# Mamba-2 block with a gated expert layer on one core: transposed inputs and B rows by VectorE and DRAM instead of TensorE, rounding copies moved to ScalarE

## The chip, the cores and the metric

The kernel runs on one core of a Trainium2 chip. The metric is the device time of one execution in microseconds (us). A core has TensorE for matmuls (PE in the profile, PEld for its weight loads), VectorE (DVE), ScalarE (ACT), GpSimd (POOL) and a queue of its own, SyncE (SP), which here only issues DMAs. Matmuls write PSUM, everything else works on SBUF or reads PSUM.

## What is computed

There are 8 batches of 2048 tokens with 256 channels. Cut to what matters:

```
mod = (silu(c) @ wmod).reshape(8, 6, 1, 256)        # sa, ca, ga, sb, cb, gb; ga, gb kept away from 0
h = layernorm(x) * (1 + ca) + sa
z, xBC, dt = split(h @ W_in)                        # 512, 768, 8 columns
xBC = silu(causal_conv4(xBC) + conv_b)
xs, B, C = split(xBC)                               # 512 = 8 heads x 64, 128, 128
dt = softplus(dt + dt_bias);  A = -exp(A_log)
y = ssd(xs, dt, A, B, C) + xs * D                   # scan over tokens; B, C shared by all heads
y = rmsnorm(y * silu(z)) * norm_w
x = x + ga * (y @ W_out)
h = layernorm(x) * (1 + cb) + sb
w = softmax(h @ gate_w + gate_b), under 0.1 set to 0, renormalised
x = x + gb * sum_e w[:, e] * (h @ expert_w[e] + expert_b[e])      # 8 experts
```

The kernel takes the scan in chunks of 128 tokens. In a chunk, y is the sum of an off-diagonal part, the state before the chunk read by C, and a diagonal part, (C B^T, masked and decayed, per head) times xs. The state is then decayed and the chunk's B^T xs is added.

## The kernel before

A tile is 128 tokens, and there are 128 tiles; four tiles are a group of 512 tokens (32 groups), two tiles a pair. Projections and convolution are done for a group with channels on the partitions: `feat` holds 6 blocks of 128 channels (4 of inputs, one of B, one of C) by 512 tokens. The scan, the output projection and the experts are done by tile.

Every step is a small function, such as `ydiag_`, that waits on semaphores, issues its instructions on one engine and counts up one semaphore. The order of the steps on each engine is written out by hand in long lists: a start, a loop over groups with the steps of some ten tiles interleaved, and an end. Each engine runs its list strictly in that order, so a step that waits holds back all that stands behind it. SP's list of DMAs works in the same way.

Matmuls on large operands are done in three passes, with both sides split into a rounded part (`_hi`) and the rest (`_lo`). The steps that matter here, by tile or group:

- `ft0` to `ft5` (PE): one block of 128 channels of the convolution's projection each, 12 matmuls; then `cacc` (ACT) and three taps (DVE, L1615), and a SiLU (ACT, L976) after every second block. With the last SiLU `feat` of the group is ready.
- `G_` (PE): C B^T of the tile into `py`, and B turned by a matmul with the identity (L2582); `gs_` (DVE) masks, and `bt_` (ACT, L1024) copies the turned B to SBUF.
- `xT_` (PE, L2591): four transposes of the inputs into `px`; `xt_` (ACT, L1049) copies them to SBUF as tokens by 512 channels.
- `yoff_` (PE): four matmuls into `px`, the same bank, after `xt_`. `y1_` (DVE) empties it.
- decay matrices `lm`: rows of cumulated decays go to DRAM (`put_cs`) and come back broadcast over the partitions (`load_L`); ACT (L1030, L1040) and `M_` (DVE, L1677, times `gs`) finish them. `load_E` brings `ebc` likewise.
- `ydiag_` (PE): 8 heads, each a matmul with 64 weight columns (`xt`) on `lm`, into `py`; even heads use the upper, odd ones the lower 64 partitions of the output. `y3_` (DVE, L1691) empties `py`.
- `xs_` (POOL) scales `xt`; `state_` (PE) multiplies `bt` by it into `px`; `S_` (DVE, L1705) adds it to the decayed state, which the next tile's `yoff_` reads.
- `z_`, `hT_`, `h2T_`, `mix`, `mix2`, `wout_` (12 matmuls of 256 columns), `wgT_`, `bias_`, and the experts `e0` to `e3_` (6 matmuls of 512 columns each) are the rest of PE's work. Experts trail the scan by six or more tiles. `xD0`, `xD1` (DVE, L1797) and `xA0`, `xA1` (ACT, L1113) empty the experts' two banks.
- `n_hi` (DVE, L1593) and `h2hi_` (DVE, L1747): copies that round the two normalised inputs, once per pair; the rest parts `n_lo` and `h2lo_` (POOL) follow.
- `use_table` loads an activation table on ACT (L929) where a step needs another one than the last.

`ex`, `x2` (9 buffers), `h2_hi` and `h2_lo` (3 each) are rings in SBUF.

Of the kernel before, what the change touches and what calls it, by code (L numbers as in the profile page):

```python
# [7 lines left out]
ALU = mybir.AluOpType  # L8
ACT = mybir.ActivationFunctionType
# [5 lines left out]
P = 128  # L15


def adaln_mamba_moe(nc, x_in, w_in, conv_w, conv_b, dt_bias, a_log, d_skip, norm_w, w_out,
# [26 lines left out]
    NX2 = 9  # L45
    NH2 = 3
# [8 lines left out]
    cs_dram = nc.dram_tensor("cs_rows", [NG, 2, T * NH * P], F32, kind="Internal").ap()  # L55
    x_tok = x_in.rearrange("b l d -> (b l) d")
    out_tok = out.rearrange("b l d -> (b l) d")

    with ExitStack() as ctx:  # L59
# [6 lines left out]
        def sem(name):  # L66
# [30 lines left out]
        bt = sb("bt", [P, 2, P])  # L97
        xt = sb("xt", [P, DI])
# [70 lines left out]
        s_E = sem("s_E")  # L169
        s_L = [sem("s_L0"), sem("s_L1")]  # L170
# [4 lines left out]
            "hT", "mix", "mix2", "ft", "z", "cs", "G", "xT", "yoff", "ydiag", "state", "wout", "h2T", "wgT", "bias", "expD", "expA", "gt",  # L175
            "n_h", "mixe", "cacc", "gzs", "silu", "u", "ln", "lndt", "e3", "csTe", "L", "Lx", "bt", "xt", "sq", "y_hi", "h2e", "gexp", "wTe",
            "biasE", "exA", "gtE",
            "n_st", "n_ag", "n_xn", "n_hi", "tapA", "tapB", "tapC", "mixr", "nabs", "w1", "dts", "cse", "es",
# [70 lines left out]
        def squares(j):  # L249
            return y4[:, 1] if j else ysq[:]  # L250

# [40 lines left out]
        def _(sp):  # L292
# [49 lines left out]

            do(load_xin, sp, 4)
            do(put_cs, sp, 0)
            do(load_E, sp, 0)
            do(load_xres, sp, 0)
            do(load_L, sp, 0)
            do(load_xres, sp, 1)
            do(load_L, sp, 1)
            do(load_E, sp, 1)  # L350
            do(load_xin, sp, 8)
            do(load_L, sp, 2)
            do(load_E, sp, 2)
            do(load_L, sp, 3)
            do(load_E, sp, 3)
            do(load_xres, sp, 3)
            do(load_xres, sp, 2)
            do(put_cs, sp, 4)
            do(load_L, sp, 4)
            do(load_L, sp, 5)  # L360
            do(load_E, sp, 4)
            do(load_E, sp, 5)
            do(load_xin, sp, 12)
            do(load_L, sp, 6)
            do(load_E, sp, 6)
            do(load_xres, sp, 4)
            do(load_L, sp, 7)
            do(load_xres, sp, 5)
            do(load_E, sp, 7)
            do(put_cs, sp, 8)  # L370
# [4 lines left out]
            do(load_E, sp, 8)  # L375
            do(load_E, sp, 9)
            do(load_L, sp, 10)
            do(load_xin, sp, 16)
            do(load_xres, sp, 8)

            for n in range(16, NTILE + 0, T):
                do(load_L, sp, n - 5)
                do(load_E, sp, n - 6)
                do(store, sp, n - 16)
                do(load_xres, sp, n - 7)
                do(store, sp, n - 15)
                do(store, sp, n - 14)
                do(load_E, sp, n - 5)
                do(put_cs, sp, n - 4)
                do(load_L, sp, n - 4)  # L390
                do(load_xres, sp, n - 6)
                do(load_E, sp, n - 4)
                do(load_L, sp, n - 3)
                do(load_xres, sp, n - 5)
                do(store, sp, n - 13)
                do(load_xres, sp, n - 4)
                do(load_xin, sp, n + 4, T)
                do(load_E, sp, n - 3)
                do(load_L, sp, n - 2)

            do(store, sp, NTILE - 16)
            do(load_E, sp, NTILE - 6)
            do(load_L, sp, NTILE - 5)
            do(load_xres, sp, NTILE - 7)
            do(load_E, sp, NTILE - 5)
            do(put_cs, sp, NTILE - 4)
            do(load_xres, sp, NTILE - 6)
            do(store, sp, NTILE - 15)
            do(load_E, sp, NTILE - 4)
            do(load_L, sp, NTILE - 3)  # L410
            do(store, sp, NTILE - 14)
            do(load_L, sp, NTILE - 4)
            do(store, sp, NTILE - 13)
            do(load_xres, sp, NTILE - 5)
            do(load_E, sp, NTILE - 3)
            do(load_L, sp, NTILE - 2)
            do(load_xres, sp, NTILE - 4)
            do(load_xres, sp, NTILE - 3)
            do(load_E, sp, NTILE - 2)
            do(load_L, sp, NTILE - 1)  # L420
            do(store, sp, NTILE - 12)
            do(store, sp, NTILE - 10)
            do(store, sp, NTILE - 11)
            do(load_xres, sp, NTILE - 2)
            do(load_E, sp, NTILE - 1)
            do(load_xres, sp, NTILE - 1)
            do(store, sp, NTILE - 3)
            do(store, sp, NTILE - 6)
            do(store, sp, NTILE - 4)
            do(store, sp, NTILE - 5)  # L430
            do(store, sp, NTILE - 2)
            do(store, sp, NTILE - 9)
            do(store, sp, NTILE - 7)
            do(store, sp, NTILE - 8)
# [6 lines left out]
        def _(pool):  # L441
# [59 lines left out]
            def xs_(pool, x):  # L501
                pool.wait_ge(S["xt"], x.n + 1)
# [3 lines left out]
                pool.tensor_tensor(xs[:], xt[:], spread(e3[:, x.q, 0, x.t], NH, HD), ALU.mult).then_inc(S["xs"], 1)  # L506
# [45 lines left out]
            def h2lo_(pool, x):  # L552
                pool.wait_ge(S["h2hi"], x.pair + 1)
                if x.pair >= NH2:
                    pool.wait_ge(S["expA"], 4 * (x.pair - NH2 + 1))
                pool.tensor_tensor(h2_lo[:, x.pair % NH2], h2f[:], h2_hi[:, x.pair % NH2].bitcast(F32),
                                   ALU.subtract).then_inc(S["h2lo"], 1)
# [37 lines left out]
            e_second(pool, 1)  # L595
            e_second(pool, 2)
            do(n_ve, pool, 4)
            do(n_rstd, pool, 4)
            do(halo, pool, 4)
            do(xd_, pool, 0)  # L600
            do(xs_, pool, 0)
            do(scd_, pool, 0)
            do(n_lo, pool, 4)
            do(y2_, pool, 0)
            do(xd_, pool, 1)
            do(n_lo, pool, 6)
            do(y2_, pool, 1)
            do(xs_, pool, 1)
            do(scd_, pool, 1)
            do(xd_, pool, 2)  # L610
            e_second(pool, 3)
            do(xs_, pool, 2)
            do(rs_, pool, 0)
            do(y2_, pool, 2)
            do(x2r_, pool, 0)
            do(xd_, pool, 3)
            do(n_ve, pool, 8)
            do(scd_, pool, 2)
            do(x2r_, pool, 1)
            do(n_rstd, pool, 8)  # L620
            do(y2_, pool, 3)
            do(xs_, pool, 3)
            do(ve2_, pool, 0)
            do(scd_, pool, 3)
            do(rstd2_, pool, 0)
            do(scd_, pool, 4)
            do(n_lo, pool, 8)
            do(h2lo_, pool, 0)
            do(xd_, pool, 4)
            do(rs_, pool, 2)  # L630
# [2494 lines left out]
```

## Time and profile before

| | |
|---|---|
| median of 3 runs | 2103.02 us (2099.47 to 2104.77) |
| profiled execution, its own time | 2102.47 us |
| span of its instructions | 2100.7 us |
| mean granted clock of TensorE | 0.993 of full speed |
| busy: PE, PEld | 2055.6 us (98%), 1759.5 us (84%) |
| busy: ACT, DVE, POOL | 1797.6 us (86%), 1751.8 us (83%), 1632.8 us (78%) |
| DMA | 160.94 MB in 152197 packets; main queue 24.0% of 16 engines |

The span runs from the first to the last instruction; 1.8 us of the execution's time lie around it. A busy share is an average over the start, 30 like stretches and the end. A PE instruction's own duration includes a modelled end that overlaps the next; the distance from start to start says what it takes. Times of a timeline are us from the span's start.

### The profile page before, as it was taken

What the parts mean: (1) busy time and instruction counts of PE and PEld (TensorE: products, weight loads), DVE (VectorE), ACT (ScalarE), POOL (GpSimd) and SP (SyncE); (2) the same over time, 40 slices, a digit from 0 to 9 for tenths busy, and PEclk for the clock granted to TensorE, in tenths of its full rate; (3) what the DMA queues carried; (4) which work ended last, traced back from release to release, by engine and by line L of the source; (5) the groups of instructions that cost most, each with busy time, mean ns of one, the idle gap of its engine ahead of it and who ended that gap; (6) DMA issues with size and microseconds to landing.
All of it is one profiled execution on the core that took longest, in us unless ns stands there. A gap on an engine that the chain in (4) does not pass through costs nothing. (4 is left out here: it accounts for less than half of the span.)

```text
span 2100.7 us, 49785 instructions
## 1 busy us (share of the span) xinstructions
PE 2055.6 (98%) x15714; PEld 1759.5 (84%) x15714; DVE 1751.8 (83%) x3813; ACT 1797.6 (86%) x4276; POOL 1632.8 (78%) x1753
## 2 busy tenths in 40 slices
PE   6899999999999999999999999999999999999998
PEld 5678888888888888888888888888888888888885
DVE  6888888888888888888888888888888888888873
ACT  5788898888988888988889988889988889988883
POOL 3567887778887788887778887788877778877787
PEclk9899999999999999999999999999999999999999
DMA  4222222221222221221222222222222222222210
GB/s 159 77 82 60 86 84 67 72 92 59 87 79 65 80 92 59 87 75 59 89 81 69 87 67 64 92 78 73 87 67 64 92 72 79 87 67 65 82 54 24
DMA packets 152197, 160.94 MB, mean 77 GB/s; under 512 B 15129, under 2 KB 134529, under 8 KB 151937
## 3 DMA queue, kind: packets, MB, share of 16 engines
q1 hardware_dynamic: 150160, 157.63, 24.0%
q8 instruction: 129, 2.11, 0.4%
q14 instruction: 132, 1.07, 0.2%
q10 hardware_dynamic: 1776, 0.12, 0.1%
HBM read 139.88 MB, written 17.83 MB: 75 GB/s over the span
## 5 line engine op out<-in xcount | busy, mean ns | idle before, releaser
L1615 DVE SCALAR_TENSOR_TENSOR feat<-pa,cw,feat 128x512 f32<-128x512 f32 x567 | 424.1, 748 | 59.9 <-ACT feat L967 49.6
L2471 PE MATMUL pe<-e_hi,h_hi 128*128 128x512 f32 x1024 | 457.9, 447 | 3.2 <-ACT ex L1113 1.9
L2471 PE MATMUL pe<-e_hi,h_lo 128*128 128x512 f32 x1024 | 402.2, 393 | 0.0
L2471 PE MATMUL pe<-e_lo,h_hi 128*128 128x512 f32 x1024 | 400.0, 391 | 0.0
L2471 PE MATMUL pa<-h_hi,w_hi 128*128 128x260 f32 x1260 | 370.5, 294 | 2.9 <-DVE feat L1615 2.6
L1030 ACT ACTIVATE lm<-lm,e3in 128x128 f32<-128x128 f32 x1024 | 322.3, 390 | 47.3 <-DMA lm<-cs_rows 47.2
L2471 PE MATMUL pa<-h_lo,w_hi 128*128 128x260 f32 x1260 | 355.5, 282 | 0.0
L2471 PE MATMUL pa<-h_hi,w_lo 128*128 128x260 f32 x1260 | 354.7, 281 | 0.0
L1040 ACT ACTIVATE lm<-lm,lndt 128x128 f32<-128x128 f32 x1024 | 325.8, 393 | 0.8
L561 POOL TENSOR_TENSOR ex<-ex 128x512 f32<-128x512 f32 x128 | 165.1, 1289 | 169.2 <-ACT ex L1113 169.1
L1797 DVE SCALAR_TENSOR_TENSOR eacc<-pe,wg,eacc 128x256 f32<-128x256 f32 x512 | 244.3, 477 | 33.4 <-PE pe L2471 19.0
L1113 ACT ACTIVATE ex<-pe,wg 128x256 f32<-128x256 f32 x512 | 212.1, 465 | 60.2 <-issue 41.6
L2471 PEld LDWEIGHTS pa<-h_hi,w_hi 128*128 128x128 f32 x1260 | 238.7, 189 | 22.7 <-DVE feat L1615 13.9
L929 ACT ACT_TABLE_LOAD x189 | 242.5, 1283 | 4.7 <-issue 1.3
L2471 PEld LDWEIGHTS pe<-e_hi,h_hi 128*128 128x128 f32 x1024 | 192.9, 188 | 58.6 <-issue 33.7
L2471 PEld LDWEIGHTS pa<-h_lo,w_hi 128*128 128x128 f32 x1260 | 239.0, 190 | 1.8 <-issue 0.2
L2471 PEld LDWEIGHTS pa<-h_hi,w_lo 128*128 128x128 f32 x1260 | 238.3, 189 | 0.0
L2471 PEld LDWEIGHTS pe<-e_lo,h_hi 128*128 128x128 f32 x1024 | 193.6, 189 | 45.7 <-issue 20.1
L2471 PEld LDWEIGHTS pe<-e_hi,h_lo 128*128 128x128 f32 x1024 | 192.1, 188 | 44.6
L506 POOL TENSOR_TENSOR xs<-xt,e 128x512 f32<-128x512 f32 x128 | 161.8, 1264 | 78.4 <-ACT xt L1049 78.3
L1677 DVE TENSOR_TENSOR lm<-lm,gs 128x1024 f32<-128x1024 f32 x128 | 184.3, 1440 | 3.7 <-ACT lm L1040 0.5
L522 POOL TENSOR_TENSOR state<-state,e 128x512 f32<-128x512 f32 x128 | 136.4, 1066 | 53.6 <-issue 50.7
(187 smaller groups left out, 5436.9 us busy)
## 6 DMA issues: line engine op xcount, KB each, us to landing
lm<-cs_rows SPq DMA_DIRECT2D x128, 512.0 KB, 4.4
ebc<-cs_rows SPq DMA_DIRECT2D x256, 128.0 KB, 3.7
xin<-_attn_hidden_states_dram SPq DMA_DIRECT2D x32, 512.0 KB, 4.1
xres<-_attn_hidden_states_dram SPq DMA_DIRECT2D x128, 128.0 KB, 3.3
out_dram<-x SPq DMA_DIRECT2D x128, 128.0 KB, 3.1
gz<-in_L_wmod_dram SPq DMA_DIRECT2D x2, 512.0 KB, 8.9
ex<-in_L_ffn_expert_w_dram SPq DMA_DIRECT2D x1, 1024.0 KB, 10.2
x<-in_L_ffn_expert_w_dram SPq DMA_DIRECT2D x1, 1024.0 KB, 12.3
```

Of the source, the lines that this page charges most:

```text
L506: pool.tensor_tensor(xs[:], xt[:], spread(e3[:, x.q, 0, x.t], NH, HD), ALU.mult).then_inc(S["xs"], 1)
L522: pool.tensor_tensor(state[:, x.j], state_before(x), spread(e3[:, x.q, 1, x.t], NH, HD), ALU.mult).then_inc(S["scd"], 1)
L561: pool.tensor_tensor(ex[:, x.j, 0:2], ex[:, x.j, 0:2], ex[:, x.j, 2:4], ALU.add).then_inc(S["exs"], 1)
L929: nc.scalar.preload_act_table_set(name)
L1030: last = act.activation(lm[:, x.j, h], lm[:, x.j, h], ACT.Relu, scale=-1.0, bias=e3in[:, x.q, 0, x.t, h:h + 1])
L1040: last = act.activation(lm[:, x.j, h], lm[:, x.j, h], ACT.Exp, scale=-1.0, bias=lndt[:, x.q, x.t, h:h + 1])
L1113: last = act.activation(ex[:, x.j, 2 * i + e], pe_[:, 1, e * DM:(e + 1) * DM], ACT.Copy, scale=wg[:, x.q, x.t, c:c + 1])
L1615: dve.scalar_tensor_tensor(out=acc, in0=proj_bank(x, i)[:, :, 1 + j:1 + j + HT], scalar=cw[:, f, j:j + 1], in1=acc, op0=ALU.mult, op1=ALU. ...
L1677: dve.tensor_tensor(lm[:, x.j], lm[:, x.j], rep(gs[:], NH, P), ALU.mult).then_inc(S["M"], 1)
L1797: dve.scalar_tensor_tensor(out=eacc[:, x.t], in0=pe_[:, 0, e * DM:(e + 1) * DM], scalar=wg[:, x.q, x.t, c:c + 1], in1=eacc[:, x.t], op0=AL ...
L2471: return pe.matmul(o, lhsT=l, rhs=r, start=start, stop=stop, skip_group_check=True)
```

## The change

The five transposes per tile leave PE. A new step `xbT_` (DVE) turns the five blocks of `feat` (inputs and B) of a tile in 32 by 32 squares into one buffer `xbT`. SP then writes that to DRAM in blocks of 32 words so that the squares land in their turned places (`put_xb`, four DMAs, one for 32 partitions each), waits until they have landed, and reads the whole back as tokens by 640 channels (`get_xb`, one DMA into one of two buffers `xb`). `xs_`, `ydiag_` and `state_` read `xb`; `xt_` and `bt_` go, and `yoff_` no longer waits for a copy. There is one `xbT`, so `xbT_` of a tile waits until the four writes of the tile before have landed.

`n_hi` and `h2hi_` move from DVE to ACT. `ydiag_` issues two matmuls of 32 weight columns for each head instead of one of 64, so that the outputs go to four groups of 32 partitions. `x2` has 8 buffers instead of 9, `h2_hi` and `h2_lo` 2 instead of 3. The lists of all engines are written in a new order; on ACT the SiLUs and exponentials stand so that 131 table loads are issued instead of 189.

```diff
-    NX2 = 9
-    NH2 = 3
+    NX2 = 8
+    NH2 = 2
+    XB = 5
...
+            def put_xb(sp, x):
+                sp.wait_ge(S["xbT"], x.n + 1)
+                if x.n >= 2:
+                    sp.wait_ge(s_xb[x.j], 16 * x.pair)
+                rows = xb_dram[x.j].rearrange("(c i) f (q j) -> q i f c j", i=32, j=32)
+                for q in range(4):
+                    src = xbT[32 * q:32 * (q + 1)].rearrange("p f (c j) -> p f c j", j=32)
+                    with nc.allow_non_contiguous_dma(reason="blocks of 32 words"):
+                        sp.dma_start(rows[q], src).then_inc(s_put, 16)
+
+            def get_xb(sp, x):
+                sp.wait_ge(s_put, 64 * (x.n + 1))
+                if x.n >= 2:
+                    sp.wait_ge(S["xs"], x.n - 1)
+                    sp.wait_ge(S["ydiag"], x.n - 1)
+                    sp.wait_ge(S["state"], x.n - 1)
+                sp.dma_start(xb[:, x.j], xb_dram[x.j]).then_inc(s_xb[x.j], 16)
...
+            def xbT_(dve, x):
+                dve.wait_ge(S["silu"], 3 * (x.g + 1))
+                if x.n >= 1:
+                    dve.wait_ge(s_put, 64 * x.n)
+                dve.transpose(xbT[:], feat[:, x.q, 0:XB, x.tok]).then_inc(S["xbT"], 1)
...
-            def n_hi(dve, x):
+            def n_hi(act, x):
...
-                dve.tensor_copy(h_hi[:, x.q, :, LEAD + x.t * P:LEAD + (x.t + 2) * P], hf[:]).then_inc(S["n_hi"], 1)
+                act.activation(h_hi[:, x.q, :, LEAD + x.t * P:LEAD + (x.t + 2) * P], hf[:], ACT.Copy).then_inc(S["n_hi"], 1)
...
-                act.activation(xt[:], px[:, 0], ACT.Copy).then_inc(S["xt"], 1)
...
-                pe.transpose(py[:, 0, P:2 * P], feat[:, x.q, XT, x.tok], ident[:]).then_inc(S["G"], 1)
...
             def ydiag_(pe, x):
                 pe.wait_ge(S["M"], x.n + 1)
-                pe.wait_ge(S["xt"], x.n + 1)
-                pe.wait_ge(S["bt"], x.n + 1)
+                pe.wait_ge(s_xb[x.j], 16 * (x.pair + 1))
                 for h in range(NH):
-                    half = slice(h % 2 * HD, (h % 2 + 1) * HD)
-                    last = mm_(py[half, 0, h // 2 * P:(h // 2 + 1) * P], xt[:, h * HD:(h + 1) * HD], lm[:, x.j, h], True, True)
+                    for c in range(0, HD, 32):
+                        part = slice(h % 2 * HD + c, h % 2 * HD + c + 32)
+                        last = mm_(py[part, 0, h // 2 * P:(h // 2 + 1) * P], x_of_tokens(x)[:, h * HD + c:h * HD + c + 32], lm[:, x.j, h], True, True)
                 last.then_inc(S["ydiag"], 1)
```

On PE, at `G_` of a tile in the middle of the kernel, the order before has the two kinds of transposes (with `ident`) right behind it, and experts behind them:

```order
L2471 MATMUL py<-feat 128x128
L2582 MATMUL py<-ident,feat 128x128
L2591 MATMUL px<-ident,feat 128x128 x4
L2471 MATMUL pe<-e_hi,h_hi 128x512
L2471 MATMUL pe<-e_lo,h_hi 128x512
L2471 MATMUL pe<-e_hi,h_lo 128x512
```

In the change the same place, `G_` of the second tile of a group, is followed by `yoff_` at once; ahead of it stand experts, behind it `z_`:

```order
L2527 MATMUL pe<-e_hi,h_lo 128x512
L2527 MATMUL py<-feat 128x128
L2527 MATMUL px<-feat,state 128x128 x4
L2527 MATMUL pa<-h_hi,w_hi 128x256
L2527 MATMUL pa<-h_lo,w_hi 128x256
```

The transposes are gone, and `yoff_` has moved up to `G_`.

On DVE, behind the last tap of a group (L1615, first row), the order before has:

```order
L1615 SCALAR_TENSOR_TENSOR feat<-pa,cw,feat 128x512
L1703 MEMSET state 128x512
L1797 SCALAR_TENSOR_TENSOR eacc<-pe,wg,eacc 128x256 x2
L1672 TENSOR_TENSOR gs<-py,tri 128x128
L1677 TENSOR_TENSOR lm<-lm,gs 128x1024
L1606 TENSOR_TENSOR mo<-pd,badd 128x48
L1723 SCALAR_TENSOR_TENSOR x<-pd,rs,gates 128x256 x2
L1686 TENSOR_TENSOR y<-px,ebc 128x512
```

In the change the three first `xbT_` of a group stand there. This is from the first of them to the second:

```order
L1655 STREAM_TRANSPOSE xbT<-feat 128x640
L1668 TENSOR_TENSOR mo<-pd,badd 128x48
L1853 SCALAR_TENSOR_TENSOR eacc<-pe,wg,eacc 128x256 x2
L1785 SCALAR_TENSOR_TENSOR x<-pd,rs,gates 128x256 x2
L1748 TENSOR_TENSOR y<-px,ebc 128x512
L1655 STREAM_TRANSPOSE xbT<-feat 128x640
```

and from there to the third and what it stands ahead of (`y3_` and `S_` of the group's first tile):

```order
L1853 SCALAR_TENSOR_TENSOR eacc<-pe,wg,eacc 128x256 x2
L1790 BN_STATS st<-x 128x6
L1734 TENSOR_TENSOR gs<-py,tri 128x128
L1739 TENSOR_TENSOR lm<-lm,gs 128x1024
L1638 BN_STATS st<-xin 128x6
L1796 BN_AGGR mv<-st 128x2
L1655 STREAM_TRANSPOSE xbT<-feat 128x640
L1753 TENSOR_TENSOR y<-py,y 128x512
L1767 TENSOR_TENSOR state<-px,state 128x512
```

`gs_` and `M_` of the group's first tile have moved behind two of the new steps, `y3_` and `S_` behind three.

On SP, the DMAs before around `put_cs` of a group are these:

```order
L341 DMA out_dram<-x 128x256 x2
L331 DMA ebc<-cs_rows 64x4x128 x2
L314 DMA cs_rows<-rows 32x2x128
L323 DMA lm<-cs_rows 128x1024
L337 DMA xres<-in_L_attn_hidden_states_dram 128x256
L331 DMA ebc<-cs_rows 64x4x128 x2
```

The stretch of the change in which the first three tiles of a group are put and got is:

```order
L358 DMA xb_rows<-xbT 160x4x32 x4
L366 DMA xb<-xb_rows 128x640
L317 DMA xin<-in_L_attn_hidden_states_dram 128x4x256
L358 DMA xb_rows<-xbT 160x4x32 x4
L330 DMA lm<-cs_rows 128x1024
L338 DMA ebc<-cs_rows 64x4x128 x2
L366 DMA xb<-xb_rows 128x640
L358 DMA xb_rows<-xbT 160x4x32 x4
L348 DMA out_dram<-x 128x256
```

Five DMAs per tile have come in; the first `get_xb` and the load of `xin` stand ahead of the second tile's writes. The group's fourth tile is put later, and its `get_xb` stands right behind `put_cs`.

## Rows read from the trace of the kernel before

**Rows 1.** Busy time of PE, PEld, DVE, ACT, POOL, 300 to 1900 us.

```profile
300.00:1900.00 1600.00, 1597.45 (x12356) 1375.16 (x12355) 1368.90 (x2978) 1413.23 (x3371) 1285.70 (x1365) 1.00 0.25 78
```

**Rows 2.** Timeline of PE: start us, us, what it is, how many.

```profile
1000.12 0.27 PE L2582 MATMUL py<-ident,feat 128*128 128x128 f32 x1
...
1000.90 0.39 PE L2471 MATMUL pe<-e_lo,h_hi 128*128 128x512 f32 x1
1001.13 0.40 PE L2471 MATMUL pe<-e_hi,h_lo 128*128 128x512 f32 x1
```

**Rows 3.** Timeline of PE a little later: single steps, start to start.

```profile
1002.05 1.05 PE L2471 MATMUL px<-feat,state 128*128 128x128 f32 x8
1002.86 0.36 PE L2471 MATMUL pa<-h_hi,w_hi 128*128 128x256 f32 x1
...
1005.86 1.09 PE L2471 MATMUL py<-lm,xt 128*64 128x128 f32 x16
1006.88 0.50 PE L2471 MATMUL pe<-e_hi,h_hi 128*128 128x512 f32 x1
...
1008.38 0.28 PE L2471 MATMUL pd<-wo_hi,y_hi 128*128 128x256 f32 x1
...
1009.81 0.28 PE L2471 MATMUL pa<-h_hi,w_hi 128*128 128x260 f32 x1
...
1011.67 1.02 PE L2471 MATMUL px<-xs,bt 128*128 128x512 f32 x2
...
1012.76 0.40 PE L2471 MATMUL pe<-e_lo,h_hi 128*128 128x512 f32 x1
...
1014.00 0.43 PE L2471 MATMUL pd<-hf,wdt 128*32 128x128 f32 x8
...
1015.01 0.66 PE L2591 MATMUL px<-ident,feat 128*128 128x128 f32 x4
```

**Rows 4.** Groups of instructions from 300 to 1900 us: count, busy, mean ns.

```profile
L929 ACT ACT_TABLE_LOAD x151 | 193.7, 1283 | 2.7
L1062 ACT ACTIVATE y_hi<-y 128x512 fp32r<-128x512 f32 x102 | 63.7, 625 | 0.6
...
L1615 DVE SCALAR_TENSOR_TENSOR feat<-pa,cw,feat 128x512 f32<-128x512 f32 x451 | 337.5, 748 | 46.7 <-ACT feat L967 38.4
L1797 DVE SCALAR_TENSOR_TENSOR eacc<-pe,wg,eacc 128x256 f32<-128x256 f32 x405 | 193.1, 477 | 10.4 <-PE pe L2471 0.3
L1677 DVE TENSOR_TENSOR lm<-lm,gs 128x1024 f32<-128x1024 f32 x101 | 146.5, 1451 | 2.8 <-issue 0.2
L1691 DVE TENSOR_TENSOR y<-py,y 128x512 f32<-128x512 f32 x102 | 70.2, 688 | 15.2 <-POOL y L527 14.8 <-issue 0.2
L1593 DVE CAST h_hi<-hf 128x512 fp32r<-128x512 f32 x51 | 33.9, 665 | 0.0
L1747 DVE CAST h_hi<-h2f 128x512 fp32r<-128x512 f32 x50 | 21.0, 419 | 0.0
```

**Rows 5.** Timelines of PE, DVE and ACT behind a group's last block of channels.

```profile
1047.92 0.28 PE L2471 MATMUL pa<-h_hi,w_lo 128*128 128x260 f32 x1
1051.33 0.74 DVE L1615 SCALAR_TENSOR_TENSOR feat<-pa,cw,feat 128x512 f32<-128x512 f32 x1
1053.51 1.05 ACT L976 ACTIVATE feat<-feat 128x1024 f32<-128x1024 f32 x1
```

**Rows 6.** DMA issues: count, KB each, median us to landing; the main queue.

```profile
lm<-cs_rows SPq DMA_DIRECT2D x128, 512.0 KB, 4.4
out_dram<-x SPq DMA_DIRECT2D x128, 128.0 KB, 3.1
cs_rows<-rows SPq DMA_DIRECT2D x32, 32.0 KB, 1.5
q1 hardware_dynamic: 150160, 157.63, 24.0%
```

**Rows 7.** Timeline of SP's issues: start us, us, how many.

```profile
1022.25 1.24 SPq L331 DMA_DIRECT2D ebc<-cs_rows  x2
```

More of the change, by code:

```diff
@@ L2587, in xT_ @@
                 pe.wait_ge(S["silu"], 3 * (x.g + 1))
-                if x.n >= 1:
-                    pe.wait_ge(S["S"], x.n)
-                for f in range(XT):
-                    last = pe.transpose(px[:, 0, f * P:(f + 1) * P], feat[:, x.q, f, x.tok], ident[:])
-                last.then_inc(S["xT"], 1)
-            def yoff_(pe, x):
-                pe.wait_ge(S["xt"], x.n + 1)
                 if x.n >= 1:
@@ L2775, in _ @@
-            do(state_, pe, 3)
-            do(ft5, pe, 4)
-            do(h2T_, pe, 0)
+            do(z_, pe, 4)
+            do(yoff_, pe, 4)
+            do_mix(mix, pe, 2)
             do(wout_, pe, 3)
-            do_mix(mix, pe, 2)
-            do(z_, pe, 4)
-            do(xT_, pe, 4)
             do_mix(mix2, pe, 2)
+            do(z_, pe, 6)
+            do(ydiag_, pe, 4)
+            do(G_, pe, 5)
+            do(state_, pe, 4)
             do(hT_, pe, 10)
-            do(yoff_, pe, 4)
@@ L2819, in _ @@
+            do(ft5, pe, 8)
             do(wout_, pe, 6)
[L2820 to L2824 removed]
+            do(h2T_, pe, 4)
             do(e2, pe, 1)
             do(wout_, pe, 7)
[L2827 to L2834 removed]
@@ L2919, in _ @@
-                do(e3_, pe, n - 13)
-                do_mix(mix, pe, n - 8)
-                do(xT_, pe, n - 6)
+            do(e0, pe, NTILE - 18)
+            do_mix(mix, pe, NTILE - 14)
+            do(G_, pe, NTILE - 12)
+            do(yoff_, pe, NTILE - 12)
+            do_mix(mix2, pe, NTILE - 14)
+            do(e1, pe, NTILE - 18)
+            do(e2, pe, NTILE - 18)
+            do(e3_, pe, NTILE - 18)
+            do(hT_, pe, NTILE - 6)
+            do(z_, pe, NTILE - 12)
+            do(e0, pe, NTILE - 17)
@@ new lines, in _ @@
+            do(ydiag_, pe, NTILE - 12)
+            do(state_, pe, NTILE - 12)
+            do(e1, pe, NTILE - 17)
+            do(G_, pe, NTILE - 11)
+            do(yoff_, pe, NTILE - 11)
+            do(z_, pe, NTILE - 10)
+            do(e3_, pe, NTILE - 17)
+            do(ydiag_, pe, NTILE - 11)
+            do(wout_, pe, NTILE - 12)
+            do(e2, pe, NTILE - 17)
+            do(h2T_, pe, NTILE - 14)
+            do(ft0, pe, NTILE - 8)
+            do(state_, pe, NTILE - 11)
+            do_mix(mix, pe, NTILE - 12)
```

2021 lines of the change are left out of this document (1000 added, 1021 removed).

## Prediction, written before the result was known

> **What bounds the kernel now.** I read first the busy time by stretch. From 300 to 1900 us PE is busy for 1597 of 1600 us, while ACT has 88%, DVE 86% and POOL 80% [rows 1]. A busy PE can hide stalls in stretched matmuls, so the second view is the timeline of PE, from start to start: a pass of 512 columns follows the next after 0.23 us again and again [rows 2, 3], with no hole between steps. So PE's work itself sets the time, and the copy `y_hi`, one per tile, gives the pace: 102 in 1600 us, 15.7 us per tile or 62.8 per group [rows 4]. What PE no longer does is a gain, as long as nothing new makes it wait. ACT and DVE have 7 to 9 us of idle time per group; that is the cover for all that is added there.
>
> **What is removed from PE.** The B transpose starts at 1000.12, the four input transposes follow, then experts. The second expert pass starts at 1000.90, so the first stood at 0.23 before it, at 1000.67 [rows 2]: five transposes take 0.55 us. For 128 tiles that is 70.4 us, 2.2 us per group. Nothing takes their place on PE.
>
> `ydiag_` becomes 16 matmuls of 32 weight columns instead of 8 of 64. Before, its 16 records take 1.02 us including the change of the array's shape (1005.86 to 1006.88) [rows 3]. `mix` is the nearest row for four groups of 32 columns: its 8 + 8 + 16 records take 1.01 us (1014.00 to 1015.01). So 32 records in four groups cost what 16 cost in two: nothing gained, nothing lost. If only two went at a time, it would cost 0.87 us more per tile, 111 us in all; `mix` speaks against that.
>
> **ACT.** Copies that round are added, two `n_hi` and two `h2hi_` per group, at the price of `y_hi`, 0.63 us: 2.5 us. Two table loads of 1.28 us per group go (189 to 131 in all): 2.6 us [rows 4]. That alone pays for it, and `xt_` and `bt_` go on top. ACT gets looser. Cost on the path: nothing.
>
> **DVE.** The two pairs of rounding copies go: 2 x 0.67 + 2 x 0.42 = 2.2 us per group. Four transposes of 640 columns come. The trace has none. A bound below is the copy of 0.42 us for 512 columns, 0.52 for 640; above, the whole product of 1024 columns, 1.45 us [rows 4]. The tap steps are nearest in size: 0.75 for 512 and, in the same form, 0.48 for 256 columns, so 0.27 per 256 more and 0.88 us for 640. I take 0.88: 3.5 us per group, 1.3 more than goes. DVE then stands at 55 of some 61 us. No bound by itself, but tight.
>
> The Trainium skill (Vector Engine (DVE) Microarchitecture Reference, section 3.8) says that the 32 by 32 transpose keeps up one element per cycle and lane. With the 0.96 GHz of its front page (Trainium Kernel Development and Optimization, NeuronCore Architecture) that is an estimate of 0.67 us; by it the sum below would lose its stall and come to some 2035 us. No run here shows it yet.
>
> **The way through DRAM.** This is the new chain, and I work it out for the first tile of a group, where `feat` has just become ready. Zero is the start of the last `ft5` matmul. The last tap ends at 4.15 (1051.33 + 0.74 against 1047.92) and the SiLU takes 1.05 [rows 5]; before, a table load and another SiLU stand between, in the new order they don't. `feat` is ready at 5.2, the first `xbT_` done at 6.1.
>
> P is the time from there until the four writes have landed. Two issues of `ebc` take 1.24 us, 0.62 each [rows 7]; three of them go ahead of the last write: 1.9 us. That one lands after 1.5 us, as the write of `cs_rows`, or 3.1, as a store of the output [rows 6]. P is 3.4 to 5.0 by these. For the first tile I take 4.1. For the second, P2, I take 4.7, since `get_xb` and the load of `xin` are issued just ahead of it and share its queue. Bounds far out: if issuing cost nothing, 1.5. If each 128-byte piece cost as much as the mean packet of now, 24.0% x 2100.7 x 16 / 150160 = 0.054 us, 160 pieces on each of 16 engines take 8.6 us, and P is 10.1.
>
> DVE is held: the second `xbT_` waits for the first tile's writes and ends at 7.0 + P1. Then come two expert steps (0.95), statistics and `gs_` (at most 0.48 and 0.24, by columns), and `M_` (1.45) [rows 4]: `M_` ends at 10.1 + P1. The third `xbT_` ends at 7.9 + P1 + P2, and then `y3_` and `S_`, 0.69 each: `S_` ends at 9.3 + P1 + P2.
>
> When does PE want them? Between zero and `ydiag_` of that tile stand, in the new order: rest of `ft5` 0.12, `wout_` 1.43, `h2T_` 0.44 (four transposes), experts 1.38, `mix` 1.01, `G_` 0.2, `yoff_` 0.81, `mix2` 0.2, three experts 4.14, `hT_` 0.44, `z_` with the change of shape 3.00, experts 1.38: 14.5 us [rows 2, 3]. So P1 may be 4.4 before `ydiag_` waits for `M_`. `get_xb`, if it lands like the larger `lm` after 4.4 [rows 6], is there at 14.6: also on the edge. Then `ydiag_` 1.02, the state 0.86 (1011.67 to 1012.76 less a pass), experts 1.38, `G_` 0.2 [rows 3]: `yoff_` of the second tile stands at 18.0 and waits for `S_` if P1 + P2 is over 8.7. Mine is 8.8.
>
> So the chain just fits, or just does not. The landings in the trace scatter by about 1 us. An early one gives PE nothing back, a late one stalls it, so I price the edge at 0.5 us per group, 16 us. Each us more of P costs 2 us per group, 64 us in all, since two writes lie one behind the other on DVE. The third tile's `get_xb` has 5 us to spare, and the fourth `xbT_` comes 9 us behind the third.
>
> **SP.** Per group 16 writes and 4 loads, some 12 us of issuing, in a queue that mostly waits. What is queued behind a waiting `get_xb` is the next `lm` and `ebc`; their users are 10 us off.
>
> **Smaller rings.** With two `h2` buffers, `h2hi_` of a pair waits for the experts of the pair before the last. The last pair's eight expert steps, 8 x 1.38 = 11 us of PE, cover it. Eight `x2` instead of nine have a store of 3.1 us to wait for and a tile's 15 us of room. Nothing.
>
> **Sum.** 2102.5 (the profiled execution, 0.5 below the median) - 70.4 + 16 = 2048 us.
>
> **Rivals.**
> (a) The forecast: PE keeps most of the 2.2 us per group. Stalls of 0 to 1.3 us give 2032 to 2074. Chance 0.62.
> (b) The writes land late, and DVE, held by them, becomes PE's wait: slower. It decides at P1 + P2 = 8.7 + 2.2 = 10.9, 5.5 each. At 6 each the stall is 3.3 per group, 1.1 more than is saved: 2102 + 35 = 2137. At 10.1 each it would be near 2400. For it: 2560 pieces of 128 bytes per tile, a kind of write that this trace lacks, and a single `xbT`. Against: issue and landing rows that give 3.4 to 5.0. Chance 0.17. The Trainium skill (DMA: Bandwidth & Descriptors, Specifications) has a rule that speaks for it: pieces under 512 bytes are written by read-modify-write, below line rate. No run here shows what that costs.
> (c) The transpose costs like the 1024-column product, 1.45 us. Three of them lie ahead of `S_`: 1.7 us later, so with the 0.1 that is late anyway and the same edge some 2.1 of 2.2 us are lost: 2099, no change. Partly so, 2080 to 2096. Chance 0.12.
> (d) P of about 5 each: stall 1.3 to 2.0, 2074 to 2096. Chance 0.09.
>
> **Chances.** A measurement of this kernel tells 0.3% (6 us) from no change. Faster: 0.62 + 0.09 + half of (c) = 0.77. Same: the other half, 0.06. Slower: 0.17. The range reaches from 2026 (no stall, and 6 us less in the start, whose PE has idle time) to 2110 (P near 5.6); below it lie 0.03, above it 0.15. The forecast's own range is 2032 to 2074.
>
> **What would show it.** Right: no transposes by `ident` of `feat` on PE, `ydiag_` still at about 1.0 us, 131 table loads, DVE transposes near 0.9 us, `xb_rows` landing under 3 us, and PE's waits short, for `M_`, `xb` or `state` at the start of a group. Wrong: long waits of DVE for `xb_rows` ahead of `xbT_`, with PE waiting behind DVE; `ydiag_` near 1.9 us; DVE over 95%.

## The result, and the profile after

The kernel became slower: 2148.88 us (median of 4 runs, 2145.46 to 2150.78) against 2103.89 us before (4 runs beside it), a ratio of 1.0216, 95% interval 1.0196 to 1.0236. The forecast was 2048 us, its range 2026 to 2110. The profiled execution has a span of 2149.1 us.

First the stretch from 300 to 1900 us (busy time of PE, PEld, DVE, ACT, POOL; then the granted clock, the DMA share, GB/s). It answers to [rows 1]:

```profile
300.00:1900.00 1600.00, 1556.95 (x13359) 1298.72 (x13359) 1369.13 (x2956) 1337.06 (x3188) 1270.43 (x1354) 1.00 0.45 117
```

PE was busy for all but 2.6 of 1600 us; now it idles for 43. No other engine got near its limit. So PE waits, as it did not before. Where? I cut the span at a mark that both kernels have, the four products by `dA_pad` at the start of `cs_`: the fourth group's starts at 207.0 us before and 221.6 after, the last group's at 1980.9 and 2008.3. Stretches of before:

```profile
0.00:207.00 207.00, 177.22 (x1315) 149.07 (x1315) 161.71 (x362) 159.93 (x375) 122.37 (x143) 0.94 0.30 96
207.00:1980.90 1773.90, 1770.06 (x13707) 1523.38 (x13706) 1516.51 (x3298) 1566.20 (x3732) 1418.28 (x1507) 1.00 0.25 76
1980.90:2100.70 119.80, 108.36 (x696) 87.02 (x694) 73.60 (x155) 71.49 (x169) 92.18 (x104) 0.99 0.16 51
```

The same of after:

```profile
0.00:221.60 221.60, 179.82 (x1437) 148.90 (x1438) 165.94 (x363) 159.72 (x365) 117.79 (x139) 0.90 0.45 123
221.60:2008.30 1786.70, 1740.44 (x14940) 1451.40 (x14940) 1529.41 (x3295) 1494.44 (x3564) 1417.80 (x1509) 1.00 0.45 117
2008.30:2149.10 140.80, 114.59 (x749) 88.83 (x747) 74.72 (x157) 68.74 (x163) 94.02 (x105) 0.92 0.23 62
```

The start is 14.6 us longer, the 28 groups of the middle 12.8, the end 21.0. By the forecast each group was to be 1.7 us shorter (2.2 less, 0.5 of stall). So the middle missed by 12.8 + 28 x 1.7 = 60 us, and start and end, with the other four groups, by 35.6 + 4 x 1.7 = 42. These are two questions. The middle has two parts as well: PE's idle time grew from 3.8 to 46.3 us, and its busy time fell by 29.6 us (1770.1 to 1740.4), where 28 x 2.2 = 61.6 were to go.

Groups of instructions from 300 to 1900 us (count, busy, mean ns, idle time before them), beside [rows 4]:

```profile
L1020 ACT ACT_TABLE_LOAD x100 | 128.3, 1283 | 1.8
L1655 DVE STREAM_TRANSPOSE xbT<-feat 128x640 f32<-128x640 f32 x100 | 83.2, 832 | 54.6 <-DMA xb_rows<-xbT 54.6
L1048 ACT ACTIVATE h_hi<-h2f 128x512 fp32r<-128x512 f32 x50 | 31.2, 623 | 0.0
L1041 ACT ACTIVATE h_hi<-hf 128x512 fp32r<-128x512 f32 x50 | 30.9, 619 | 0.0
```

The prices are as forecast. The 54.6 us of idle time of DVE ahead of the turn are new, and what ended them is a write that landed. Who waits for DVE, says the list of PE's waits in the same stretch (us, times, longest):

```profile
PE py L2527 <- DVE y L1753: 23.3, 24, 2.7
PE pd L2527 <- ACT y L1149: 11.8, 19, 0.6
PE pa L2527 <- ACT rows L1124: 4.5, 25, 0.3
```

L1753 is `y3_`; `G_` of the next tile waits for it, once per group. One such place, first on SP (issues: start us, us, how many):

```profile
1009.58 2.65 SPq L358 DMA_DIRECT2D xb_rows<-xbT  x4
1013.87 0.33 SPq L366 DMA_DIRECT2D xb<-xb_rows  x1
1014.69 0.39 SPq L317 DMA_DIRECT2D xin<-_attn_hidden_states_dram  x1
1015.18 3.86 SPq L358 DMA_DIRECT2D xb_rows<-xbT  x4
```

then on DVE (in brackets the idle time before it and what ended it):

```profile
1008.72 0.83 DVE L1655 STREAM_TRANSPOSE xbT<-feat 128x640 f32<-128x640 f32 x1
...
1013.95 0.84 DVE L1655 STREAM_TRANSPOSE xbT<-feat 128x640 f32<-128x640 f32 x1 [0.39 <-DMA xb_rows<-xbT]
...
1019.27 0.43 DVE L1638 BATCH_NORM_STATS2 st<-xin 128x6 f32<-128x256 f32 x1 [0.97 <-DMA xin<-_attn_hidden_states_dram]
...
1021.25 0.84 DVE L1655 STREAM_TRANSPOSE xbT<-feat 128x640 f32<-128x640 f32 x1 [1.47 <-DMA xb_rows<-xbT]
1022.01 0.65 DVE L1753 TENSOR_TENSOR y<-py,y 128x512 f32<-128x512 f32 x1
1022.59 0.67 DVE L1767 TENSOR_TENSOR state<-px,state 128x512 f32<-128x512 f32 x1
```

and on PE:

```profile
1018.81 1.08 PE L2527 MATMUL py<-lm,xb 128*32 128x128 f32 x32
...
1022.81 0.46 PE L2527 MATMUL py<-feat 128*128 128x128 f32 x2 [0.48 <-DVE y L1753]
```

`ydiag_` is done at 1019.8, so `y3_` could run. It stands behind the third turn, and that waits for the second tile's four writes until 1021.2 (before it, the statistics `n_st` wait 0.97 us for the late tokens). The first tile's writes are issued in 2.65 us; the second's, behind the read `get_xb` and the load of `xin`, take 3.86. From the end of a turn to its last landing it is 4.3 us for the first tile and 6.7 for the second (medians over 22 groups, issue and landing of each write).

DMA issues of the stretch (count, KB each, median us to landing), and the main queue of the whole execution, beside [rows 6]:

```profile
xb_rows<-xbT SPq DMA_DIRECT2D x400, 80.0 KB, 3.0
xb<-xb_rows SPq DMA_DIRECT2D x100, 320.0 KB, 3.0
...
q1 hardware_dynamic: 504464, 241.55, 43.0%
```

### The profile page after: what moved, and what is told of

It reads as the page before. It is cut to its first block and busy times, and to the rows that moved or that the text cites. A ratio compares the mean times of both kernels' runs of the same rounds, so it can differ in the third digit from the quotient of the medians.

```text
span 2149.1 us, 53180 instructions
## 1 busy us (share of the span) xinstructions
PE 2034.8 (95%) x17122; PEld 1689.1 (79%) x17122; DVE 1770.1 (82%) x3813; ACT 1722.9 (80%) x4090; POOL 1629.6 (76%) x1753
## 5 line engine op out<-in xcount | busy, mean ns | idle before, releaser
L2527 PE MATMUL pe<-e_hi,h_hi 128*128 128x512 f32 x1024 | 433.3, 423 | 13.0 <-ACT ex L1206 7.4
L2527 PE MATMUL pa<-h_hi,w_hi 128*128 128x260 f32 x1260 | 384.9, 305 | 14.8 <-DVE feat L1677 5.7
L617 POOL TENSOR_TENSOR y<-y,xd 128x512 f32<-128x512 f32 x128 | 187.8, 1467 | 185.5 <-DVE y L1748 182.2
L652 POOL TENSOR_TENSOR ex<-ex 128x512 f32<-128x512 f32 x128 | 175.1, 1368 | 172.5 <-ACT ex L1206 172.5
L1074 ACT ACTIVATE feat<-pa,cb,cw 128x512 f32<-128x512 f32 x189 | 146.2, 773 | 133.6 <-PE pa L2527 133.5
L596 POOL TENSOR_TENSOR xs<-xb,e 128x512 f32<-128x512 f32 x128 | 163.3, 1275 | 33.1 <-PE px L2527 20.1
L1739 DVE TENSOR_TENSOR lm<-lm,gs 128x1024 f32<-128x1024 f32 x128 | 171.3, 1338 | 11.7 <-ACT lm L1140 11.4
```

Of the source, the lines that this page charges most:

```text
L596: pool.tensor_tensor(xs[:], x_of_tokens(x), spread(e3[:, x.q, 0, x.t], NH, HD), ALU.mult).then_inc(S["xs"], 1)
L617: pool.tensor_tensor(y4[:, x.j], y4[:, x.j], xd[:], ALU.add).then_inc(S["y2"], 1)
L652: pool.tensor_tensor(ex[:, x.j, 0:2], ex[:, x.j, 0:2], ex[:, x.j, 2:4], ALU.add).then_inc(S["exs"], 1)
L1074: act.activation(feat[:, x.q, f].rearrange("p (a n) -> p a n", a=2), proj_bank(x, i)[:, :, HALO:HALO + HT], ACT.Identity, bias=cb[:, f:f + ...
L1739: dve.tensor_tensor(lm[:, x.j], lm[:, x.j], rep(gs[:], NH, P), ALU.mult).then_inc(S["M"], 1)
L2527: return pe.matmul(o, lhsT=l, rhs=r, start=start, stop=stop, skip_group_check=True)
```

## The experiments

Each was timed against the kernel before. Start, middle and end are cut in its profiled execution at the same mark as above.

| kernel | median us | ratio to before, interval | start | middle | end |
|---|---|---|---|---|---|
| before | 2103.89 | 1 | 207.0 | 1774.0 | 119.8 |
| changed | 2148.88 | 1.0216 (1.0196 to 1.0236) | 221.6 | 1786.7 | 140.7 |
| e1 whole rows | 2106.07 | 1.001 (0.9997 to 1.0023) | 219.1 | 1745.9 | 140.9 |
| e2 y3 first | 2112.5 | 1.0044 (1.0027 to 1.0061) | 223.1 | 1749.0 | 138.7 |
| e3 y3 first, `xin` later | 2119.96 | 1.0077 (1.0059 to 1.0096) | 227.8 | 1756.6 | 137.9 |
| e4 two parts, old order | 2180.11 | 1.0358 (1.0338 to 1.0378) | 216.2 | 1842.6 | 121.6 |
| e5 four groups, old order | 2098.38 | 0.9997 (0.9981 to 1.0013) | 211.0 | 1771.0 | 120.1 |
| e6 e1 with e2 | 2105.71 | 1.0015 (1.0003 to 1.0028) | 221.1 | 1743.9 | 137.3 |
| e7 e2, squares, expert step | 2131.75 | 1.0137 (1.0117 to 1.0158) | 223.8 | 1766.2 | 136.2 |
| e8 tail: last pair's rounding | 2149.81 | 1.0232 (1.0201 to 1.0263) | 223.4 | 1786.1 | 138.8 |
| e9 e2, squares | 2113.51 | 1.0047 (1.003 to 1.0063) | 225.2 | 1754.5 | 138.8 |
| e10 tail: additions | 2151.55 | 1.0237 (1.0218 to 1.0256) | 224.7 | 1785.9 | 134.9 |
| e11 e9, e10, first read | 2109.82 | 1.0037 (1.0023 to 1.0051) | 221.1 | 1747.6 | 134.6 |
| e12 old order of the end | 2141.08 | 1.0182 (1.0149 to 1.0214) | 223.1 | 1788.5 | 129.9 |
| e13 e2, e12, first read | 2101.7 | 0.9993 (0.9978 to 1.0008) | 221.3 | 1750.6 | 130.0 |
| e14 `xin` later alone | 2128.24 | 1.0127 (1.0101 to 1.0154) | 224.7 | 1762.4 | 138.0 |
| e15 e13, start moved | 2101.29 | 1.0 (0.9984 to 1.0015) | 218.7 | 1746.7 | 130.1 |

### The middle: late writes

**e1.** One write of whole rows; the kernel leaves out the exchange of blocks between the partitions, so it does not compute the block's result:

```diff
-                for q in range(4):
-                    src = xbT[32 * q:32 * (q + 1)].rearrange("p f (c j) -> p f c j", j=32)
...
-                        sp.dma_start(rows[q], src).then_inc(s_put, 16)
+                sp.dma_start(xb_dram[x.j], xbT[:]).then_inc(s_put, 16)
```

> The changed kernel with one write of whole rows (2560 bytes for each partition) in place of four writes of 32-word pieces; the blocks are then not exchanged between the partitions, so that part of the transpose is left out, everything else stays. Late-writes theory (the second and third turn of a group wait for the four writes before them, and y3, S and M queue behind them on VectorE): a write then lands about 3 us after the turn in place of 4.3 and 6.4, the waits of the turns fall from 2.1 to under 0.7 us per group, and most of the 2.6 us of stalls per group in the middle go: 2065 to 2090 us. New-order theory (start, end and the order itself cost, whatever the writes do): 2135 to 2150 us.

43 us come back, nearly all of it in the middle (40.8). That is 16 us short of the range of the late-writes theory: not all of the 2.6 us of stall per group were this wait. The middle is still 1745.9 - (1774.0 - 61.6) = 33.5 us above what the forecast would make it without any stall, 1.2 per group; 15 of these are idle time of PE (18.8 against 3.8), and 18.6 are busy time that did not go (1727.1, so 43.0 less than before). The turn waits less and `y3_` hardly at all (DVE's and PE's waits, 300 to 1900 us):

```profile
DVE xbT L1651 <- DMA xb_rows<-xbT: 11.2, 26, 1.7
...
PE pd L2523 <- ACT y L1145: 12.4, 20, 0.6
PE pa L2523 <- ACT rows L1120: 4.4, 25, 0.3
PE py L2523 <- DVE y L1749: 0.4, 1, 0.4
```

**e2.** One step moved, in the loop and behind it:

```diff
-                do(xbT_, dve, n - 6)
                 do(y3_, dve, n - 8)
                 do(S_, dve, n - 8)
+                do(xbT_, dve, n - 6)
```

> The changed kernel with one step moved on VectorE: the third turn of a group stands behind y3 and S of the tile before the last, not ahead of them. Late-writes theory: PE waits for y3 once per group (23.3 us in 25 groups) because y3 stands behind a turn that waits; that goes, 0.9 us times 32 groups, so about 2115 to 2130 us. If something else holds y3, or another wait takes its place: 2140 to 2155 us.

36 us come back, more than expected, though the writes are as late as before (4.3 and 6.7 us). PE's waits from 300 to 1900 us:

```profile
PE pd L2527 <- ACT y L1149: 13.8, 20, 1.1
PE pa L2527 <- ACT rows L1124: 4.5, 25, 0.3
```

**e6.** Both edits together, again without the exchange of blocks.

> The changed kernel with both: whole rows in one write (the exchange of blocks left out, as in the first experiment) and y3 and S ahead of the third turn. Late-writes theory: both take away one and the same wait, so they do not add up: 2095 to 2108 us, near the first experiment's 2106 us. If the writes cost by something else too (their traffic, the queue's time), the sum of both gains: 2065 to 2075 us.

2105.71, as the first alone. The two take away one and the same wait: the writes cost by holding `y3_` behind the turn. Against e2 alone it is 6.8 us less, so all else that the small writes do, their traffic and SP's time, comes to no more than that.

**e14.** What makes the second write late? This kernel puts the load of `xin` behind it, and on DVE the first statistics that need it behind `S_` (not shown); `get_xb` stays ahead of the write, and the third turn ahead of `y3_`:

```diff
-                do(load_xin, sp, n)
                 do(put_xb, sp, n - 7)
+                do(load_xin, sp, n)
```

> The changed kernel with the load of the next group's tokens behind the second write of a group on SP's queue and their first statistics behind S on VectorE; the third turn still stands ahead of y3 and S. Queue theory: the second write then lands 4.3 us after its turn in place of 6.7, as when this was moved together with y3; the two writes come to 8.6 us in place of 11.0, under the 8.7 at which the prediction let S and y3 be in time, so most of the 38 us of the middle go: 2112 to 2125 us. If the length of the second write does not decide: 2140 to 2155 us.

The issue of the second write and of the third, in this kernel:

```profile
1004.97 0.33 SPq L366 DMA_DIRECT2D xb<-xb_rows  x1
1005.92 2.64 SPq L358 DMA_DIRECT2D xb_rows<-xbT  x4
1008.60 0.63 SPq L317 DMA_DIRECT2D xin<-_attn_hidden_states_dram  x1
...
1013.56 3.61 SPq L358 DMA_DIRECT2D xb_rows<-xbT  x4
```

Four issues take 2.64 us again, and the second write lands after 4.3 us in place of 6.7, though `get_xb` still stands right ahead of it. So it was the load of `xin` that made it late, and not that read. PE's wait for `y3_` is gone from its list, and the middle gets 24 us shorter; the whole gains a little less than expected. The load does not vanish: now the third write, behind `lm`, `ebc` and `get_xb`, lands after 8.7 us, and `ydiag_` waits for rows at times (`py <- DMA xb<-xb_rows`, 3.9 us in 7 times). So the stall needed both, the late write and the place of `y3_`: of the 41 us that e1 gives back in the middle, the one gives 24 and the other 38.

**e3.** The same move on SP together with `y3_` and `S_` first.

> As the last one, and the load of the next group's tokens is issued behind the second write of a group, not ahead of it, with the first statistics of those tokens behind the third turn. Late-writes theory with the queue as its cause: the second write lands at about 4.4 us in place of 6.4 us after its turn, the third turn waits for nothing, 2100 to 2125 us. If the queue's order does not matter: as the last one within 5 us.

The write lands after 4.3 us and the third turn waits for nothing, yet the time is 7.5 us longer than with `y3_` first alone. With `y3_` out of the way a shorter write had little to give, and the later token load has a cost of its own, 7.6 us of the middle. Part of it shows in PE's waits from 300 to 1900 us: 3.6 us for `xb` and 2.2 for `h_lo`, 0.4 in all for these in e2. The same move in e14 so gave back its 24 us in spite of such a cost.

**e9 and e7.** The next wait in PE's list is for the squares. e9 moves them:

```diff
-                do(ca0, act, n - 4)
                 do(sq_, act, n - 7)
+                do(ca0, act, n - 4)
```

> The changed kernel with y3 and S ahead of the third turn, and on ScalarE the squares of a tile ahead of the first tap of the next group; TensorE's own order is left as it is. If the wait for the squares (13.8 us in 26 groups with the first step alone) is paid in full: 2112 less 32 times 0.5, so 2093 to 2100 us, and the 19 us that the run before last lost were those of the expert step put ahead of the fourth feature step. If the squares' place was what lost them: 2125 to 2135 us.

e7, run before it, had in addition an expert step put where PE waits for the rows of `cs_`:

```diff
-                do(ft3, pe, n - 8)
                 do(e1, pe, n - 15)
+                do(ft3, pe, n - 8)
```

> The changed kernel with y3 and S ahead of the third turn, and two more steps moved: on ScalarE the squares of a tile ahead of the first tap of the next group, and on TensorE one expert step ahead of the fourth feature step, where TensorE waits for the copies of the cumulative sums. If the middle's remaining loss is these two waits (0.6 and 0.34 us per group): 30 us less than with the first step alone, 2080 to 2090 us, faster than before. If other waits follow in their place: 2100 to 2115 us.

The wait for squares goes (3.5 us are left in e9), and the time stays at 2113.5: neither of my two numbers. Others appear in its place (for `qs` and the gate, 4.6 and 3.5 us). e7 lost 18 us more, by the expert step: `ft3` comes later, its taps too, and PE waits for them:

```profile
PE pa L2527 <- DVE feat L1677: 25.3, 25, 1.0
```

### The other parts, in the old order

**e4 and e5.** The kernel before with the four column groups and the copies on ACT, each `n_hi` and `h2hi_` right behind the step that writes its source, and then with the column groups alone.

```diff
+                    for c in range(0, HD, 32):
+                        part = slice(h % 2 * HD + c, h % 2 * HD + c + 32)
```

> The kernel before, in its own order, with two parts of the change: the diagonal product in four column groups, and both rounding copies on ScalarE (right behind the step that writes their source). The transposes stay on TensorE, the rings stay long. If these parts cost nothing by themselves: 2095 to 2115 us, as before. If the copies on ScalarE hold up its other work: over 2115 us, and that share of the loss is not the transposes'.

> The kernel before with the diagonal product in four column groups and nothing else. The prediction held it at nothing (each step about 1.0 us either way): 2095 to 2110 us, and then the 78 us that the two parts cost in the old order are those of the rounding copies on ScalarE. If the four groups cost: up to 2180 us.

The column groups cost nothing (2098.38 us). The copies cost the whole 78 us. PE's largest wait in e4 from 300 to 1900 us is for DVE's taps:

```profile
PE pa L2471 <- DVE feat L1645: 29.5, 25, 1.2
```

How the copies come to hold the taps is not shown: the taps wait for ACT's first tap step for 17.3 us there, and for 38.4 before [rows 4]. ACT has 189 table loads in all in e4, as before, and 131 in the changed kernel. The loads that were to pay for the copies go only with the new order.

### Start and end

**e8 and e10.** At the end PE waits for ACT, and its clock falls. The changed kernel (PE busy, granted clock, DMA share, GB/s):

```profile
2048.00:2092.00 44.00, 38.94 (x312) 1.00 0.23 67
2092.00:2096.00 4.00, 0.87 (x4) 0.85 0.05 16
2096.00:2100.00 4.00, 3.96 (x9) 0.50 0.05 17
```

From the start of one product to the next it is 3.5 us here (2092.5 to 2096.0), 3.2 of them idle; behind that the clock stands at 0.50, the lower of its two levels, and the next twelve products of 512 columns take 427 ns from start to start in place of 227. ACT's `xA0` waits there for `out_` of the tile seven from the end, which GpSimd has put behind work of later tiles. e8 moves the last pair's rounding copy and remainder forward (the lower piece, on GpSimd); e10 also the upper, and the like for the tile five from the end:

```diff
+            do(out_, pool, NTILE - 7)
             do(rs_, pool, NTILE - 2)
...
-            do(out_, pool, NTILE - 7)
             do(exb_, pool, NTILE - 6)
...
+            do(h2lo_, pool, NTILE - 2)
             do(exs_, pool, NTILE - 4)
...
-            do(h2lo_, pool, NTILE - 2)
```

> The changed kernel with only the tail touched: the last pair's rounding copy and its remainder (h2_hi, h2_lo) stand ahead of the experts of the tile before the last pair, in place of behind them. If the short ring and its place in the order make the end long: the 3.1 us that TensorE waits at the end go, and some of its lower clock: 2140 to 2146 us. If the end is long for the order of TensorE's own steps: 2147 to 2150 us.

> The changed kernel with the tail of GpSimd's list mended: the last addition of the tiles 7 and 5 from the end stands right behind its product, ahead of the first sum of a later tile and of the rounding remainder, and the last pair's rounding ahead of the experts, as in the tail run. Order-of-the-tail theory: TensorE waits 3.5 us for ScalarE, which waits for that addition, and runs its next 12 products at 427 ns in place of 227 ns after it; both go, 5 to 10 us: 2139 to 2145 us. If another wait takes its place: 2146 to 2152 us.

Neither changed the time by what can be measured, though in the profile of e10 the end is 5.8 us shorter and PE's longest idle time for `xA0` falls from 3.2 to 1.3 us; one for the gate, 1.2 in the changed kernel, has become 3.4. The rounding of the last pair is not what makes the end long.

**e12.** The last steps of four engines in the order of before, 305 lines; the turns behind `S_` of two tiles earlier. On GpSimd, for one:

```diff
-            do(exs_, pool, NTILE - 10)
-            do(xs_, pool, NTILE - 4)
-            do(xd_, pool, NTILE - 3)
...
+            do(xs_, pool, NTILE - 4)
...
+            do(exs_, pool, NTILE - 10)
```

> The changed kernel with the last steps of four engines (79 of TensorE, 61 of ScalarE, 84 of VectorE, 81 of GpSimd, from the experts of the tenth tile from the end on) sorted into the order in which the kernel before has them; the turns stand behind S of two tiles before. Order theory of the end: the end falls from 140.7 us toward the 119.8 us of before, 2128 to 2138 us. If the end is long because of the short ring or the way through DRAM, not the order: 2145 to 2155 us.

The time falls by 7.8 us in the median (one of the four runs took 2151.19); the end by 10.8, half of its 21. It now reads (busy PE, PEld, DVE, ACT, POOL, clock, ...):

```profile
2011.50:2141.50 130.00, 108.14 (x750) 84.47 (x748) 74.75 (x157) 71.01 (x165) 92.36 (x105) 0.97 0.25 68
```

PE's busy time is that of before again (108.4 there, 114.6 in the changed kernel): some 6 us are gone, with a granted clock of 0.97 in place of 0.92. PE still idles for 21.9 us, against 11.4 before.

**e11, e13, e15.** Combinations. e11 has `y3_` first, the squares, the tail of e10 and, at the start, the first `get_xb` ahead of two loads:

```diff
+            do(get_xb, sp, 0)
             do(load_L, sp, 1)
             do(load_xres, sp, 1)
-            do(get_xb, sp, 0)
```

> All that helps so far in one: y3 and S ahead of the third turn, the squares ahead of the tap, the tail of the last run, and at the start the first read of transposed rows ahead of two loads that wait. If the gains add up: 2112 less 16 for the squares, 5 for the tail, 2 for the start, so 2085 to 2095 us, faster than before. If they hide each other: 2098 to 2112 us.

2109.82 us, 2.7 less than with `y3_` first alone. The squares and the tail had given nothing by themselves (e9, e10), so this says little on whether gains add up.

e13 has `y3_` first, the old end, and that read:

> The same end, with y3 and S ahead of the third turn in the middle and the first read of transposed rows ahead of two loads that wait. If the two gains add up: 2112 less 15 to 20, so 2090 to 2100 us, a little faster than before. If the end's order gives nothing: 2107 to 2115 us.

e15 is e13 with four steps of the start moved, among them

```diff
+            do(dts_, dve, 4)
             do(tA2, dve, 4)
...
-            do(dts_, dve, 4)
```

> The last kernel (y3 and S first, old order of the end) with four steps of the start moved: the sums for the decays of the second group ahead of three taps on VectorE, one tap of that group ahead of decays on ScalarE and ahead of a normalisation on VectorE, and the read of the sixth tile's transposed rows ahead of two loads. Order theory of the start: three waits of TensorE there (3.2, 4.7 and 4.1 us) get shorter, 4 to 7 us less: 2094 to 2098 us, faster than before. If the start is long because of the way through DRAM itself or the load on ScalarE: 2100 to 2104 us.

e13 is 11 us faster than e2 and as fast as the kernel before; so the order of the middle and that of the end add up, about. e15 is no faster than e13; its start came out 2.6 us shorter in the profile, about what the starts scatter among the kernels in which the start was left alone (219.1 to 227.8). No version beat the kernel before by what can be measured.

## Why the prediction was wrong

**Right.** The five transposes are gone from PE, and `ydiag_` in four column groups is neutral, as `mix` suggested (e5; its 32 records take 1.01 us from start to start). The copies cost 0.62 us on ACT for a forecast of 0.63, and 131 table loads came. The turn takes 0.83 us for a forecast of 0.88. The estimate of 0.67 us from the Trainium skill (Vector Engine (DVE) Microarchitecture Reference, section 3.8) is a fifth too low; the measurement decides. The first write took 4.3 us for a forecast of 4.1, and `get_xb` lands after 3.0, earlier than the 4.4 of `lm` that I set for it.

**The step that failed** is "For the second, P2, I take 4.7, since `get_xb` and the load of `xin` are issued just ahead of it and share its queue". It prices the delay at 0.6 us; it is 2.4, and P2 is 6.7. The load of `xin` makes it, and `get_xb` does not (e14). The sum P1 + P2 is then 11.0 in place of 8.8, just over the 10.9 at which the prediction's rival (b), late writes that hold DVE, turns to slower; it had a chance of 0.17. The runs bear the condition out: with the sum at 8.6 or 7.7, PE's wait for `y3_` from 300 to 1900 us is gone or 0.4 us; at 11.0 it is 23.3.

| kernel | P1 | P2 | sum (in time up to 8.7) | middle us |
|---|---|---|---|---|
| changed | 4.3 | 6.7 | 11.0 | 1786.7 |
| e14 | 4.3 | 4.3 | 8.6 | 1762.4 |
| e1 | 2.2 | 5.5 | 7.7 | 1745.9 |
| e2, `y3_` not behind the turn | 4.3 | 6.7 | 11.0 | 1749.0 |

The size it gets wrong: at 11.0 the formula gives 2.3 us of stall per group, 64 in the 28 groups, and what can be had back by making the writes short is 41 (e1). PE meets the wait one step earlier than I said, at `G_`, which waits for `y3_`; I followed `S_` and `yoff_` alone.

The prediction set the small pieces beside a rule of the Trainium skill (DMA: Bandwidth & Descriptors, Specifications): writes under 512 bytes go by read-modify-write, below line rate. By the two rows of the queue, the 354304 packets that were added took (43.0% x 2149.1 - 24.0% x 2100.7) x 16 / 354304 = 0.019 us each and carry 83.9 MB, 237 bytes in the mean: 12.5 bytes per ns. Those of before had 0.054 us for 1050 bytes, 19.5 per ns. Fewer bytes per ns for the smaller packets agree with "below line rate"; that the writes go by read-modify-write no run here shows. The far bound, at 0.054 us for a piece, was far off: a piece took 0.019. That whole rows land after 2.2 us and the pieces after 4.3 is for the most part the issuing: the first three of the four writes take 2.0 us.

**The second failed step** is a term that the sum does not have: it holds the start and the end at what they were (the range allows for 6 us less in the start, and for nothing more). The change brought a new order, and I costed the steps it moved in the middle of a group and not those where the pipeline fills and drains. They cost 35.6 us more than before. At the end half of the 21.0 is the order of the steps (e12), a part of it with the lower clock behind PE's waits. The rest of the end is not settled: the short rings and the path through DRAM were not taken away there. The start was only read, and moved a little by e15: from 60 to 222 us PE waits for

```profile
PE pa L2527 <- DVE feat L1677: 5.7, 3, 4.3
PE py L2527 <- DMA xb<-xb_rows: 4.6, 2, 3.1
PE pd L2527 <- ACT y L1149: 3.5, 4, 2.4
PE px L2527 <- POOL xs L596: 2.8, 1, 2.8
```

The second and fourth of these lie on the way through DRAM, which nothing covers there; before, no such wait exists. With whole rows in one write (e1) the start is 219.1 us, so the length of the writes is not what makes it long; what it would cost without the way through DRAM was not measured.

**A third term was too large.** It is "five transposes take 0.55 us", 2.2 per group, with nothing in their place. The transposes did go, but with the writes short (e1) PE's busy time in the middle falls by 43.0 us, 1.5 per group. Whether the other 0.7 went into dearer changes from step to step in the new order, or are waits hidden within busy time, is not settled.

**ACT.** "Cost on the path: nothing" was not tested in the changed kernel's order, where PE waits 11.8 us from 300 to 1900 us for ACT's squares, against 1.0 before. In the old order the same copies cost 78 us (e4), though ACT had idle time.

**What stays open.** With `y3_` first, or the writes short, the middle is 25 to 30 us shorter than before, and 61.6 were to be saved. In e2, PE idles for 19.5 of 1600 us against 2.6 before, 18.3 of them named in its list (squares and rows); taking out the squares' wait alone gave nothing (e9). The rest is PE's busy time, as said above. A turn with two buffers, which should shorten the waits on DVE, was not tried, nor the new order with the rounding copies on DVE.

## What to carry to other kernels

Where one buffer is turned, written and turned again, add up every write in its chain, with what stands ahead of it in its queue: a large transfer just issued can delay the next by more than its own issue (here a 512 KB load, issued in 0.4 us, a write by 2.4). Ask of an in-order engine what stands behind the instruction that will wait; here moving one step two places gave back 36 of 45 us. Cost a new order at the start and the end as well, where no other work covers a longer chain.

## What the runs showed of the hardware

Four writes of 640 pieces each are issued in 2.65 us on a free queue, 0.64 each, and in 2.64 us just behind the 320 KB read of `get_xb` (e14). Behind the 512 KB load of `xin`, or behind `lm`, `ebc` and `get_xb`, they take 3.6 to 3.9 us in the places shown: the last of the four then takes 1.5 to 1.8 us. A write lands 2.2 to 2.6 us after its issue in the first two cases and 3.8 to 4.4 in the others. A single write of whole rows behind the same `xin` also lands late, 4.6 us after its issue (median in e1), against 2.2 for a group's first. And behind one idle time of PE of 3.2 us at the end the granted clock stood at 0.50, and the next twelve products took 2.4 us more than at full clock.
